# Reordering transfers, the division and the context transposes in a slot-pipelined transformer block

### What is the reference?

```python
# layer 0: cross attention, both inputs normalised and modulated by cond
xq, xkv = ada_ln(x, cond), ada_ln(ctx, cond)
x = x + attend(xq @ Wq + bq, xkv @ Wk + bk, xkv @ Wv + bv) @ Wp + bp
# layer 1: self attention, gated
xm = ln(x) * (1 + sc_sa) + sh_sa
x = x + g_sa * (attend(*split(xm @ qkv_w + qkv_b)) @ sa_proj_w + sa_proj_b)
# layer 2: cross attention with the raw context
x = x + attend(ln(x) @ q_w + q_b, *split(ctx @ kv_w + kv_b)) @ ca_proj_w + ca_proj_b
# MLP, gated
xm = ln(x) * (1 + sc_ff) + sh_ff
x = x + g_ff * (gelu(xm @ fc1_w + fc1_b) @ fc2_w + fc2_b)
# attend: softmax(q k^T / 4) v for each head
```

### What was edited?

SyncE issues the padding transfers of q and k ahead of the store of the maxima. The maxima lie in DRAM in another order, so that one transfer reads them back in place of four. VectorE divides ahead of the output's two operations. The transposes of the raw context run one slot earlier, into another PSUM bank, with the copy after the q and k copies of that slot and one more buffer. The v projection comes ahead of the transposed scores, save in the slots that take in an element.

```diff
-        crT = ring(4, "crT", [P, KT, P])
+        crT = ring(5, "crT", [P, KT, P])
-        max_dram = [nc.dram_tensor(f"max_scratch{j}", (P, 32), F32, kind="Internal").ap() for j in range(2)]
+        max_dram = [nc.dram_tensor(f"max_scratch{j}", (32, P), F32, kind="Internal").ap() for j in range(2)]
...
# SyncE
-                    sp.wait_ge(m_padded[before[1]], 64 * (before[0] + 1))
-                sp.dma_start(max_dram[slot % 2], nmT[slot % 2][:, :]).then_inc(m_stored[l], 16)
+                    sp.wait_ge(m_padded[before[1]], 16 * (before[0] + 1))
+                sp.dma_start(max_dram[slot % 2].rearrange("j (k i) -> k j i", k=4), nmT[slot % 2][:, :]).then_inc(m_stored[l], 16)
...
-                for c in range(C4):
-                    sp.dma_start(qp[l][HD:P:32, c, :].bitcast(F32).rearrange("p (k i) -> p k i", k=4),
-                                 max_dram[slot % 2].rearrange("(k c g) i -> c g k i", k=4, g=G)[c]).then_inc(m_padded[l], 16)
+                sp.dma_start(qp[l][HD:P:32, :, :].bitcast(F32),
+                             max_dram[slot % 2].rearrange("(c g) q -> g c q", g=G)[:, 0:C4]).then_inc(m_padded[l], 16)
...
-                if task_c(slot):
-                    store_max(slot, *task_c(slot))
                 if task_b(slot):
                     pad_q(slot, *task_b(slot))
                     pad_k(slot, *task_b(slot))
                 if task_c(slot):
+                    store_max(slot, *task_c(slot))
                     pad_max(slot, *task_c(slot))
...
# ScalarE
+            def context_copy(n):
                 act.wait_ge(tc_done, n + 1)
-                after(act, v_done[2], n - 3)
-                nc.scalar.copy(flat(crT[n % 4][:, :, :]), Y2[:, D:2 * D]).then_inc(tc_copied, 1)
+                after(act, v_done[2], n - 4)
+                nc.scalar.copy(flat(crT[n % 5][:, :, :]), Y1[:, 0:D]).then_inc(tc_copied, 1)
...
                 if task_b(slot):
                     kq_copy(slot, *task_b(slot))
+                if task_i(slot + 1) is not None:
+                    context_copy(task_i(slot + 1))
                 if task_d(slot):
                     exps(slot, *task_d(slot))
...
# VectorE
+                if task_n(slot):
+                    divide(slot, *task_n(slot))
                 if task_fc2(slot) is not None:
                     finish(task_fc2(slot))
-                if task_n(slot):
-                    divide(slot, *task_n(slot))
...
# TensorE
             def transpose_context(slot, n):
-                after_task(pe, v_copied, last(task_b, slot))
-                y2_free(slot)
+                pe.wait_ge(xc_loaded[n % 2], 32 * (n // 2 + 1))
+                after_task(pe, att_copied, last(task_d, slot - 1))
                 for t in range(KT):
-                    last_op = nc.tensor.transpose(Y2[:, D + t * P:D + (t + 1) * P], c_in[n % 2][:, t * P:(t + 1) * P], ident)
+                    last_op = nc.tensor.transpose(Y1[:, t * P:(t + 1) * P], c_in[n % 2][:, t * P:(t + 1) * P], ident)
...
             def attend(slot, n, l):
                 pe.wait_ge(v_copied[l], n + 1)
                 after_task(pe, att_copied, last(task_d, slot - 1))
+                if last(task_i, slot + 1) is not None:
+                    pe.wait_ge(tc_copied, last(task_i, slot + 1) + 1)
...
                 if task_a(slot):
                     project_out(slot, *task_a(slot))
+                if task_i(slot + 1) is not None:
+                    transpose_context(slot, task_i(slot + 1))
+                if task_b(slot) and slot % STEP != 0:
+                    project_v(slot, *task_b(slot))
                 if task_d(slot):
                     scores_transposed(slot, *task_d(slot))
                 if task_i(slot) is not None:
                     transpose_inputs(slot, task_i(slot))
-                if task_b(slot):
+                if task_b(slot) and slot % STEP == 0:
                     project_v(slot, *task_b(slot))
...
-                if task_i(slot) is not None:
-                    transpose_context(slot, task_i(slot))
```

More of the change, by code:

```diff
@@ L519, in gelu @@
                 last_op.then_inc((gelu_a_done, gelu_done)[half], 1)
+            context_copy(0)
             for slot in range(SLOTS):
@@ L712, in y2_free @@
                         return pe.wait_ge(gelu_done, task_fc1(s) + 1)
-                    if task_i(s) is not None:
-                        return pe.wait_ge(tc_copied, task_i(s) + 1)
                     if task_b(s):
@@ L737, in project_kq @@
                 y0_free(slot)
-                for c0, w, tile in ((0, w_q[l], src), (D, w_k[l], (cT, src, crT[n % 4])[l])):
+                for c0, w, tile in ((0, w_q[l], src), (D, w_k[l], (cT, src, crT[n % 5])[l])):
                     for m in range(KT):
@@ L746, in project_v @@
                 y2_free(slot)
-                src = (cT, xT[(slot - 1) % 2], crT[n % 4])[l]
+                src = (cT, xT[(slot - 1) % 2], crT[n % 5])[l]
                 for t in range(KT):
@@ L761, in scores_transposed @@
                 pe.wait_ge(k_ones[l], 16 * (n + 1))
-                pe.wait_ge(m_padded[l], 64 * (n + 1))
+                pe.wait_ge(m_padded[l], 16 * (n + 1))
                 after_task(pe, max_done, last(task_c, slot))
@@ L831, in fc2 @@
                     last_op.then_inc(fc2_done, 1)
+            transpose_context(-1, 0)
             for slot in range(SLOTS):
```

### What does the profiler show before the change?

How to read it: one execution, slowest core, us unless ns; L and a number is a source line. 1 busy time by engine, 2 the same in 40 slices (tenths; PEclk the granted TensorE clock), 3 DMA queues, 4 the chain that set the end, 5 groups by cost and what they waited for, 6 DMA issues and landing times.

```text
span 2132.3 us, 61851 instructions
## 1 busy us (share of the span) xinstructions
PE 1892.9 (89%) x23882; PEld 1620.3 (76%) x23882; DVE 1462.7 (69%) x2584; ACT 1295.2 (61%) x2751; POOL 350.3 (16%) x589
## 2 busy tenths in 40 slices
PE   4479998999999999999999999999999899999976
PEld 4467887787778878877877887787777778778765
DVE  1367777777777777677777777777776767777642
ACT  0246666666666666666666666666666666666632
POOL 0111211111111111111111111111111111111100
PEclk8789999999999999999999999999999999999978
DMA  5233333333333333333333333333333333333210
GB/s 192 74 90 98 98 91 98 93 88 100 102 94 88 100 100 98 88 99 93 88 98 101 97 88 98 93 90 98 101 96 86 100 89 90 98 97 91 74 36 23
DMA packets 315010, 198.08 MB, mean 93 GB/s; under 512 B 66784, under 2 KB 304544, under 8 KB 314592
## 3 DMA queue, kind: packets, MB, share of 16 engines
q1 hardware_dynamic: 314720, 194.12, 32.0%
HBM read 61.10 MB, written 11.80 MB: 34 GB/s over the span
## 4 chain that ended last, share of the span: by engine, by line
PE 70%; DVE 16%; issue 6%; DMA 4%; SPq 2%; ACT 1%; POOL 0%; DVEq 0%; ACTq 0%; POOLq 0%
PE ps_y L741 13%; PE ps_y L819 11%; PE ps_y L829 10%; PE ps_x L768 9%; PE ps_y L749 8%; DVE nm L590 7%; PE ps_y L756 5%; DVE rsum L582 5%; PE ps_y L803 5%; PE ps_x L726 4%; DMA qp<-q 4%; PE ps_y L792 1%; DVE tmp_y L645 1%; PE ps_y L778 1%; PE ps_y L786 1%
## 5 line engine op out<-in xcount | busy, mean ns | idle before, releaser
L590 DVE TENSOR_REDUCE nm<-ps_x 128x16 f32<-128x2048 f32 x192 | 439.7, 2290 | 133.7 <-PE ps_x L726 133.7
L499 ACT ACTIVATE prob<-ps_x 128x1024 f32<-128x1024 f32 x384 | 372.3, 1022 | 222.0 <-PE ps_x L768 221.3
L582 DVE RECIPROCAL rsum<-o_sum 128x256 f32<-128x256 f32 x192 | 334.6, 1743 | 0.0
L427 POOL TENSOR_TENSOR rstd<-ve,eps_pow 128x1 f32<-128x1 f32 x192 | 104.3, 543 | 1322.2 <-DVE ve L621 1322.2
L491 ACT ACTIVATE q<-ps_y,cols 128x128 f32<-128x128 f32 x384 | 120.0, 364 | 323.8 <-PE ps_y L741 323.8
L768 PEld LDWEIGHTS ps_x<-qp,kp 17*128 17x128 f32 x6144 | 195.9, 191 | 142.6 <-issue 142.3
L768 PE MATMUL ps_x<-qp,kp 17*128 17x128 f32 x6144 | 231.2, 288 | 75.4 <-DVE nm L590 65.8
L819 PE MATMUL ps_y<-mlpT,w_fc 128*128 128x128 f32 x2048 | 258.8, 281 | 0.9 <-ACT mlpT L454 0.9
L819 PEld LDWEIGHTS ps_y<-mlpT,w_fc 128*128 128x128 f32 x2048 | 252.2, 198 | 5.2 <-ACT mlpT L454 1.3
L829 PE MATMUL ps_y<-w_fc,hT 128*128 128x256 f32 x1024 | 241.7, 379 | 1.9 <-ACT hT L517 1.5
L741 PE MATMUL ps_y<-xT,w_q 128*128 128x128 f32 x1536 | 228.9, 293 | 2.6 <-ACT cT L454 1.7
(11 more groups left out here) (76 smaller groups left out, 2686.9 us busy)
## 6 DMA issues: line engine op xcount, KB each, us to landing
gate<-gates_scratch SPq DMA_DIRECT2D x64, 512.0 KB, 3.7
qp<-q SPq DMA_DIRECT2D x192, 128.0 KB, 2.8
kp<-k SPq DMA_DIRECT2D x192, 128.0 KB, 2.4
o_sum<-att SPq DMA_DIRECT2D x384, 64.0 KB, 1.9
qp<-q SPq DMA_DIRECT2D x192, 112.0 KB, 3.2
kp<-k SPq DMA_DIRECT2D x192, 112.0 KB, 2.4
qp<-max_scratch SPq DMA_DIRECT2D x768, 2.0 KB
x_in<-in_x SPq DMA_DIRECT2D x64, 128.0 KB, 2.1
```

What stands on the lines that cost most here:

```text
L499: nc.scalar.activation(prob[:, :, 2 * t:2 * t + 2, :], x_of[:, :, 2 * t:2 * t + 2, :], ACT.Exp, scale=SCALE).then_inc(done[l], 1)
L582: nc.vector.reciprocal(flat(rsum[:, :, :]), o_and_sum[:, 1, :]).then_inc(sum_inverted[l], 1)
L590: nc.vector.tensor_reduce(nm[slot % 2][:, 0:H].rearrange("p (c g) -> p g c", g=G), x_of, AX.X, ALU.max, negate=True).then_inc(max_done[l], 1)
```

### How fast was the old version?

| measure | before |
|---|---|
| median of 3 runs | 2145.78 us (2140.76 to 2150.6) |
| profiled execution, its own time | 2134.09 us |
| span of its profile | 2132.3 us |
| TensorE matmul busy | 1892.9 us (89%) |
| VectorE busy | 1462.7 us (69%) |
| ScalarE busy | 1295.2 us (61%) |
| GpSimd busy | 350.3 us (16%) |
| mean granted clock of TensorE | 0.969 |

### Faster or slower?

The edit cost 3.9% of the run time.

The changed kernel takes 2240.22 us (median of 4 runs, 2211.86 to 2253.33) against 2147.22 us before (median of 4, 2140.76 to 2150.6). The ratio is 1.0393, with a 95% interval of 1.0293 to 1.0493: it is slower by about 4%. Among the four runs the time goes with the granted clock: 0.928 at 2211.86 us, 0.913 at 2240.45 us, 0.908 at 2253.33 us. The profiled execution took 2240.45 us, its span is 2238.6 us, and the mean granted clock of TensorE fell from 0.969 to 0.913.

The account below looks back on a forecast made before the run. TensorE was taken to bound the three slots of each batch element. Removing 65.8 + 19.2 + 10 = 95 us of its stops from the kernel before (2147.22 us) gave a forecast of 2050 us, between 2010 and 2105.

Parts of the forecast that it names:

- the wait for the maxima: TensorE's stop before the transposed scores, 65.8 us in all, was to vanish with the reciprocal and multiply ahead of the output.
- the wait for v: TensorE's stop before the context transpose until v is added, 19.2 us, was to vanish with the moved transpose.
- the padded q and k would come earlier: Before the next slot's scores: pads gain about as much as TensorE; the 57.7 us stop stays nearly as long, 10 us counted.
- the sum of 95 us: TensorE's predicted saving over three stops: 65.8 us for the maxima, 19.2 for v, 10 for the pads.
- The bonus: TensorE's clock: fewer long stops would save some of the half clock that follows them; called possible, no size given.
- The adverse case: Pads stuck behind the gate load: 85 us return before the scores, half clock every period, about 2180 us; slower given 0.06.

### Why was the prediction wrong?

The forecast was 2050 us, from three waits of TensorE: the one for the maxima and the one for v would vanish, and the one of the scores for the transfers that copy q and k into their padded tiles (the pads) would shrink a little. "Stop" is TensorE's idle time ahead of those scores, "half clock" a granted clock of 0.50, and a period the time for one batch element.

- The main cause: the changed kernel is slower by about 4% (2240.22 against 2147.22 us) because TensorE's small stops became one long stop in each period, and its clock then went to half. The stop ahead of the scores grew from 0.95 to 2.47 us in the mean, which took back what the change had saved, the periods with half clock rose from 7 of 50 to 37 of 48, and the half clock's cost from 0.28 to 2.04 us a period. With the long stop filled by products that nothing reads, the scores coming 0.32 us later still, the changed kernel took 2140.86 us, at a mean granted clock of 0.979 and not 0.913: the loss was the clock's.
- Right: the reciprocal ahead of the output makes the wait for the maxima vanish (65.8 to 2.0 us in all), and the moved context transpose removes the wait for v (19.2 us). Outside the stop at the scores a period at full clock fell from 29.85 to 28.34 us.
- Wrong, and the step that failed: that the padded q and k would come earlier by about as much as TensorE does, so that the wait for them would stay nearly as it was and shrink by 10 us. It grew by 90 us, from 81.3 to 171.0 us. (The prediction had read it as 57.7 us; 23.6 us more of it are put down to the transfers by name.) The pads were issued 1.40 us earlier (5.00 to 3.60 us after the slot's start), but the scores that need them started only 0.17 us earlier (10.08 to 9.91). The way from the first issue to the scores grew from 5.06 to 6.14 us. The gate load, a transfer of 512 KB that SyncE too issues, some 3.1 us into the slot in both kernels, now stood right ahead of the pads and took the gain: with it issued behind them the way took 4.81 us, the stop was 0.86 us and the kernel took 2030.04 us, ratio 0.9484 to the kernel before. So the sum of 95 us counted two removed waits that didn't set the end of the slot: the landing of the pads set it, and every us that TensorE saved ahead of it was a us more of waiting. With the gate load out of the way the time came near the 2050 us that had been forecast.
- The bonus, that fewer long stops would save half clock, had the wrong sign. The number of stops fell, but the one that was left grew longer.
- The adverse case had been named: the saved 85 us come back ahead of the scores, with half clock in every period, about 2180 us. It was given 6% and its time was too low. Its first half came true in full (1.51 us out of the rest of a period, 1.52 us into the stop). The half clock was mis-sized: it was taken as 1.6 us in each of 63 periods, less the 66 us that the mean clock cost over the whole span before, 35 us more in all. In the steady stretch half clock cost only 0.28 us a period before, and it cost 2.04 us after: 1.76 us more, about 106 us over 60 periods.
- The other parts weren't at fault. With the division alone moved, the kernel before took 2168.24 to 2227.79 us, all four runs above its own 2133.59 to 2148.0; with the division alone put back, the changed kernel took 2118.65 us, ratio 0.989 to the kernel before.

### What carries over to other kernels?

Before a wait is counted as gained, follow the next event that doesn't move with it, here the landing of a transfer: what is saved ahead of it only waits longer there, and idle time that is gathered into one stop can cost more than the same time in pieces: between 300 and 1900 us TensorE was busy for 1478.64 us in the changed kernel, at a clock of 0.93, and for 1482.38 us with the division put back, in two stops a period, at 0.99. An earlier issue need be no earlier landing while a large transfer stands just ahead in the same queue: moving one 512 KB load behind four transfers of 112 to 128 KB that TensorE waits for turned a loss of 4% into a gain of 5%.

### What did the runs show of the hardware that was not expected?

- The length of one stop doesn't alone tell whether half clock follows. In the kernel after, stops between 1.53 and 3.54 us were followed by it, and others between 1.56 and 2.60 us were not. Why is not shown.
- Work that nothing reads can pay. Twelve products of 128x128, 2.94 us in each period, more than filled a stop of 2.5 us and made the changed kernel 99 us faster (2240.22 to 2140.86 us).
